# Weighting each expert slot where it is made and adding it to the stored residual by its scatter, in place of a last gather and sum

### What does this kernel compute?

```python
h = _layernorm(x, axis=-1) * (1 + ca) + sa
x = x + ga * attention(h)                  # 16 heads, window 64
h = _layernorm(x, axis=-1) * (1 + cb) + sb
logits = 30.0 * tanh(h @ w_gate / 30.0)
probs = softmax(logits)
weights = probs * mask_of_top_2(probs)     # 8 experts, 2 kept
for e in range(8):
    g = silu(h @ w1[e]) * (h @ w3[e])      # 256 -> 512
    out = out + g @ w2[e] * weights[:, e:e + 1]
x = x + gb * out                           # gb: one row of 256 for each batch of 1024 tokens
```

### What does the change do?

Each routed row carries, beside its 512 halves of data, the token's number and two weights, one for either batch, of which one is zero. From these and gb a slot forms a 128x256 factor (`row_gates`: ScalarE makes the first half of it, VectorE adds the second), and VectorE, in ScalarE's place, takes the down product out of PSUM times this factor. The residual rows are stored to `out` while the experts' weights are loaded, and the scatter adds to them in HBM; two scatters never overlap. `results`, the reading back and the sum are gone. Rows that only pad a slot go to 128 spare rows behind the output. The choice weights are formed one step earlier, before the rows are routed, and GpSimd writes them into the rows.

```diff
-ROW = 2 * E + 2
+ROW = 2 * E + 6
...
+            def store_x(H):
+
+                sp.wait_ge(s_y_done, 2 * H + 2)
+                sp.dma_start(out_v[:, H * HALF:(H + 1) * HALF, :], x_s[:, H * HALF:(H + 1) * HALF, :]
+                             ).then_inc(s_x_written, 16)
...
                 if not first:
-                    sp.wait_ge(s_y_written[a % 2], (i * 2 + a // 2 - 1) * 16)
-                sp.dma_start(x_rows[:, a, :], routed[bass.ds(row, P), :]).then_inc(s_slot_in[a], 16)
+                    sp.wait_ge(s_added, (i * 4 + a - 3) * 16)
+                sp.dma_start(x_rows[:, a, :].bitcast(f32), routed[bass.ds(row, P), :]).then_inc(s_slot_in[a], 16)
...
-            for n in range(PAIRS):
-                for k in range(TOPK):
-                    sp.dma_start(pair[:, n, k, :, :], res_v[:, k, 2 * n:2 * n + 2, :]).then_inc(s_pair_in[n], 16)
-            for n in range(PAIRS):
-                sp.wait_ge(s_summed_up, n + 1)
-                sp.dma_start(out_v[:, 2 * n:2 * n + 2, :], x_s[:, 2 * n:2 * n + 2, :]).then_inc(s_out_written, 16)
-            sp.wait_ge(s_out_written, 16 * PAIRS)
+            sp.wait_ge(s_added, SLOTS * 16)
+            sp.wait_ge(s_x_written, HALVES * 16)
+            sp.wait_ge(s_spare_written, 16)
...
-            def result(s, half, a, early):
-                act.wait_ge(s_down_ps, s + 1)
+            def first_gate(s, i, a, early):
+                act.wait_ge(s_slot_in[a], (i + 1) * 16)
                 if not early:
-                    act.wait_ge(s_y_written[a % 2], half * 16)
-                A(y_s[:, a % 2, :], o_ps[:, 0:E], ACT.Copy, scale=1 / W_SCALE).then_inc(s_y_out, 1)
+                    act.wait_ge(s_gate_row, s - 1)
+                A(row_gates[:, 0, a % 2, :], gates[:, 3, 0, :], ACT.Copy, scale=x_rows[:, a, 2 * E + 2:2 * E + 4].bitcast(f32)
+                  ).then_inc(s_gate_first, 1)
...
+            def result(s, a, early):
+                dve.wait_ge(s_down_ps, s + 1)
+                dve.wait_ge(s_gate_row, s + 1)
+                if not early:
+                    dve.wait_ge(s_added, (s - 1) * 16)
+                V.tensor_tensor(y_s[:, a % 2, :], o_ps[:, 0:E], row_gates[:, 1, a % 2, :], ALU.mult
+                                ).then_inc(s_y_out, 1)
...
                 V.tensor_copy(xT[:, a % 2, :], x_ps_h[:, 0:512]).then_inc(s_xT_done, 1)
                 if not head or a >= 1:
                     inner_lo(s - 1, a - 1)
+                if not head or a >= 2:
+                    result(s - 2, a - 2, head)
...
+                dve.wait_ge(s_gate_first, s + 1)
+                if not head or a >= 2:
+                    dve.wait_ge(s_y_out, s - 1)
+                S_(row_gates[:, 1, a % 2, :], gates[:, 3, 1, :], x_rows[:, a, 2 * E + 4:2 * E + 6].bitcast(f32),
+                   row_gates[:, 0, a % 2, :], ALU.mult, ALU.add).then_inc(s_gate_row, 1)
...
             def scatter(s, a):
                 pool.wait_ge(s_y_out, s + 1)
-                Q.indirect_dma_start(results,
-                                     bass.IndirectOffsetOnAxis(ap=x_rows[:, a, 2 * E:ROW].bitcast(u32), axis=0),
-                                     y_s[:, a % 2, :], None, bounds_check=TOPK * TOKENS - 1, oob_is_err=False
-                                     ).then_inc(s_y_written[s % 2], 16)
-
+                if s:
+                    pool.wait_ge(s_added, s * 16)
+                Q.indirect_dma_start(out,
+                                     bass.IndirectOffsetOnAxis(ap=x_rows[:, a, 2 * E:2 * E + 2].bitcast(u32), axis=0),
+                                     y_s[:, a % 2, :], None, compute_op=ALU.add).then_inc(s_added, 16)
...
             def set_places(h, c, rows):
                 pool.wait_ge(s_pay_lo, h + 1 + (rows is pay_again))
                 pool.wait_ge(s_placed, h + 1)
+                pool.wait_ge(s_weights, h + 1)
...
-                if (h := tail_at(k, 32)) is not None:
                     gate_weights(h)
```

More of the change, by code:

```diff
@@ L37 @@
 SLOTS = TOPK * TOKENS // P + NX - 1
-ROW = 2 * E + 2
-SKIP = TOPK * TOKENS
+ROW = 2 * E + 6
 HALVES = ALL // HALF
@@ L121, in layer_kernel @@
     X = mybir.AxisListType.X
-    routed = nc.dram_tensor("routed", [ROWS, ROW], f16).ap()
-    results = nc.dram_tensor("results", [TOPK * TOKENS, E], f32).ap()
+    routed = nc.dram_tensor("routed", [ROWS, ROW // 2], f32).ap()
     with ExitStack() as ctx:
@@ L218, in layer_kernel @@
         y_s = q_flat[:, 7168:8192].bitcast(f32).rearrange("p (a n) -> p a n", a=2)
+        row_gates = xn[:, :, :].rearrange("p t n -> p (t n)").rearrange("p (v a n) -> p v a n", v=2, a=2)
         xstage = hT[:, :, :, :].rearrange("p s c n -> p (s c n)").bitcast(f32)[:, 0:2048].rearrange(
@@ L242, in layer_kernel @@
         tiles_i = sb("tiles_i", [P, NX], i32)
-        PAIRS = ALL // 2
-        pair = region[:, 0:PAIRS * TOPK * 2 * E * 2].bitcast(f32).rearrange(
-            "p (a k t n) -> p a k t n", a=PAIRS, k=TOPK, t=2)
         def bank(name):
@@ L350, in layer_kernel @@
         s_y_out = sem("y_out")
[L351 to L354, removed]
+        s_gate_first = sem("gate_first")
+        s_gate_row = sem("gate_row")
+        s_weights = sem("weights")
+        s_spare_written = sem("spare_written")
+        s_x_written = sem("x_written")
+        s_added = sem("added")
         s_x_in = [sem(f"x_in{i}") for i in range(4)]
@@ L358, in layer_kernel @@
         s_slot_in = [sem(f"slot_in{i}") for i in range(4)]
-        s_y_written = [sem(f"y_written{i}") for i in range(2)]
-        s_pair_in = [sem(f"pair_in{i}") for i in range(PAIRS)]
         s_vals_crossed = [sem(f"vals_crossed{i}") for i in range(2)]
@@ L434, in _ @@
             sp.wait_ge(s_pool_ready, POOL_READY)
+            sp.dma_start(out[TOKENS:TOKENS + P, :], pad[:, 0:2 * E].bitcast(f32)).then_inc(s_spare_written, 16)
+            out_v = out[0:TOKENS, :].rearrange("(t p) n -> p t n", p=P)
+            def store_x(H):
+                sp.wait_ge(s_y_done, 2 * H + 2)
+                sp.dma_start(out_v[:, H * HALF:(H + 1) * HALF, :], x_s[:, H * HALF:(H + 1) * HALF, :]
+                             ).then_inc(s_x_written, 16)
             for H in range(HALVES):
@@ L445, in _ @@
                                  ).then_inc(s_vals_crossed[H % 2], 16)
+                if H:
+                    store_x(H - 1)
             sp.wait_ge(s_ring_filled, NTH[("q", UNITS - 1, 0)] + 1)
@@ L465, in _ @@
                 load_expert(n)
-            sp.dma_start(routed[UNUSED_ROW:UNUSED_ROW + P, :], pad[:, :]).then_inc(s_pads_written, 16)
+                if n == 18:
+                    store_x(HALVES - 1)
+            sp.dma_start(routed[UNUSED_ROW:UNUSED_ROW + P, :], pad[:, :].bitcast(f32)).then_inc(s_pads_written, 16)
             sp.wait_ge(s_rows_ready, 1)
@@ L470, in _ @@
                 row = nc.sync.value_load(counts_i[0:1, e:e + 1], min_val=0, max_val=ROWS - P)
-                sp.dma_start(routed[bass.ds(row, P), :], pad[:, :]).then_inc(s_pads_written, 16)
+                sp.dma_start(routed[bass.ds(row, P), :], pad[:, :].bitcast(f32)).then_inc(s_pads_written, 16)
             sp.wait_ge(s_routed_rows, HALVES * TOPK * HALF * 16)
@@ L922, in slot @@
                     inner_hi(s - 1, a - 1, head and a < 3)
-                if not head or a >= 2:
-                    result(s - 2, i * 2 + a // 2 - 1, a - 2, head)
+                first_gate(s, i, a, head and a < 2)
                 act.wait_ge(s_up_ps, s + 1)
@@ L937, in _ @@
                 slot(SLOTS // 4, a, False)
-            result(SLOTS - 2, (SLOTS - 2) // 2, SLOTS - 2, False)
             inner_hi(SLOTS - 1, SLOTS - 1, False)
[L940 to L947, removed]
         @block.vector
@@ L1009, in form_gates @@
                     V.tensor_copy(used_rows[:, :], base_s[:, :])
+                    V.tensor_scalar(gates_flat[:, 3, :], gates_flat[:, 3, :], 1 / W_SCALE, None, ALU.mult)
                     V.tensor_scalar(gates_flat[:, 2, :], gates_flat[:, 2, :], 1.0, None, ALU.add
@@ L1155, in gate_weights @@
                     link(V.tensor_reduce(gw[:, :], tmp[:, :, :], X, ALU.add))
-                    link(V.tensor_tensor(weight[:, k, HALF * h:HALF * (h + 1)], gw[:, :], ginv[:, :],
-                                          ALU.mult))
+                    last = V.tensor_tensor(weight[:, k, HALF * h:HALF * (h + 1)], gw[:, :], ginv[:, :],
+                                           ALU.mult)
+                    if k == 0:
+                        link(last)
+                last.then_inc(s_weights, 1)
             def placing(h):
@@ L1311, in _ @@
                 slot(SLOTS // 4, a, False)
+            result(SLOTS - 2, SLOTS - 2, False)
             inner_lo(SLOTS - 1, SLOTS - 1)
[L1314 to L1322, removed]
+            result(SLOTS - 1, SLOTS - 1, False)
         @block.gpsimd
@@ L1333, in _ @@
             pool.wait_ge(s_pool_ready, 5)
-            Q.memset(pad[:, 2 * E:ROW].bitcast(i32), SKIP).then_inc(s_pool_ready, 1)
+            pool.wait_ge(s_small_in, SMALL_IN)
```

(26 more changed lines are left out.)

### What does the profiler show before the change?

The page is one execution under the profiler, slowest core; times in us unless marked ns, Lnnn a source line. Parts: engine busy times, 40 slices in busy tenths (PEclk is TensorE's granted clock), DMA queues, the critical chain, the costliest instruction groups (busy, mean ns, idle before and its releaser), DMA issues.

```text
span 779.1 us, 13645 instructions
## 1 busy us (share of the span) xinstructions
PE 593.0 (76%) x4211; PEld 398.1 (51%) x4245; DVE 573.1 (74%) x945; ACT 447.6 (57%) x1095; POOL 416.4 (53%) x336
## 2 busy tenths in 40 slices
PE   3946998799896777898876897620599999999900
PEld 3423665466574555575554575420366666666600
DVE  5788999889989999989999977998333333333336
ACT  3757788788696667697665676663133333333331
POOL 1477678787586678588777662475022222222224
PEclk9978899999999999999998799855799999999975
DMA  8710020000010001110000035563111111111163
GB/s 327 229 42 1 1 55 1 1 1 1 13 36 1 1 15 41 24 33 1 1 28 29 1 109 190 167 222 104 55 49 51 53 52 48 53 52 52 45 189 134
DMA packets 35061, 48.93 MB, mean 63 GB/s; under 512 B 5309, under 2 KB 26175, under 8 KB 34752
## 3 DMA queue, kind: packets, MB, share of 16 engines
q1 hardware_dynamic: 31600, 39.85, 16.3%
q0 software_dynamic: 3408, 8.41, 3.0%
HBM read 32.63 MB, written 12.60 MB: 58 GB/s over the span
## 4 chain that ended last, share of the span: by engine, by line
DVE 35%; PE 33%; ACT 12%; issue 9%; POOL 3%; DMA 3%; SPq 3%; POOLq 0%; ACTq 0%; DVEq 0%
ACT exps L840 8%; DVE q_s L1112 6%; DVE neg_max L1174 4%; DVE arot L1079 3%; PE score L511 3%; PE o_ps L511 3%; PE o_ps L512 3%; PE o_ps L513 3%; PE t_ps L725 2%; PE score L512 2%; PE score L513 2%; PE y L511 2%; PE y L512 2%; PE y L513 2%; POOL routed L1351 2%
## 5 line engine op out<-in xcount | busy, mean ns | idle before, releaser
L840 ACT ACTIVATE exps<-score,neg_max 128x128 f32<-128x128 f32 x256 | 90.6, 367 | 102.6 <-DVE neg_max L1174 102.6
L1375 POOL TENSOR_TENSOR zrot<-zrot,sin_s 128x512 f32<-128x512 f32 x80 | 122.1, 1535 | 23.1 <-ACT zrot L818 23.1
L1366 POOL TENSOR_TENSOR probs<-exps,inv_sum 128x512 f32<-128x512 f32 x64 | 88.1, 1377 | 72.9 <-DVE inv_sum L1207 72.8
L1414 POOL DMA_INDIRECT results<-q_s,hT x39 | 38.4, 985 | 160.1 <-ACT q_s L917 160.1
L1361 POOL TENSOR_TENSOR arot<-arot,zrot 128x512 f32<-128x512 f32 x65 | 86.2, 1328 | 50.2 <-DVE arot L1079 48.9
L511 PE MATMUL ring<-hT,region 128*128 128x512 f16 x160 | 65.8, 411 | 55.8 <-DVE arot L1079 49.2
L672 PE MATMUL y<-region,att 128*128 128x256 f16 x768 | 100.6, 284 | 2.0 <-DVE att L1198 2.0
L672 PEld LDWEIGHTS y<-region,att 128*128 128x128 f16 x768 | 78.4, 102 | 14.5 <-DVE att L1198 2.3
L911 ACT ACTIVATE q_s<-t_ps 128x512 f16<-128x512 f32 x39 | 23.3, 597 | 103.0 <-PE t_ps L725 102.9
L1302 DVE SCALAR_TENSOR_TENSOR q_s<-y,q_s 128x512 f32<-128x512 f32 x39 | 27.0, 691 | 60.9 <-PE y L513 60.9
L1287 DVE TENSOR_TENSOR q_s<-t_ps,q_s 128x512 f16<-128x512 f32 x39 | 27.0, 692 | 60.6 <-ACT q_s L911 60.6
(11 more groups left out here) (205 smaller groups left out, 1705.1 us busy)
## 6 DMA issues: line engine op xcount, KB each, us to landing
hT<-routed SPq DMA_DIRECT2D x39, 128.5 KB, 2.0
region<-results SPq DMA_DIRECT2D x16, 256.0 KB, 5.7
region<-region SPq DMA_DIRECT2D x12, 256.0 KB, 4.3
stage<-in_w SPq DMA_DIRECT2D x6, 512.0 KB, 5.0
hT<-in_w SPq DMA_DIRECT2D x6, 512.0 KB, 5.3
arot<-in_w SPq DMA_DIRECT2D x6, 512.0 KB, 3.7
q_s<-in_w SPq DMA_DIRECT2D x6, 512.0 KB, 4.3
x_s<-in_x SPq DMA_DIRECT2D x4, 512.0 KB, 7.1
```

The lines of the kernel that those rows point to most:

```text
L840: last = A(exps[:, k % 2, j, :], score[k % 2][:, j * P:(j + 1) * P], ACT.Exp, bias=neg_max[:, k % 2, j:j + 1], accum_out=row_sum[:, k % 2, ...
L1366: Q.tensor_tensor(probs[:, k % 2], exps[:, k % 2], inv_sum[:, k % 2, :].unsqueeze(2).to_broadcast([P, 4, P]), ALU.mult).then_inc(s_normali ...
L1375: Q.tensor_tensor(z, z, sin_s[:, half * 512:(half + 1) * 512], ALU.mult).then_inc(s_turned, 1)
```

### How long did it take before?

| what | before |
|---|---|
| median of 3 runs | 778.37 us |
| profiled execution, its span | 779.1 us |
| TensorE busy, share of the span | 593.0 us, 76% |
| VectorE busy, share of the span | 573.1 us, 74% |
| TensorE busy, 650 to 700 us | 49.42 of 50.00 us, granted clock 1.00 |
| VectorE busy, 650 to 700 us | 17.84 of 50.00 us |
| TensorE busy, 750 to 779 us | 0.00 us |
| `routed` rows to SBUF, issue to landing (median of 39) | 2.0 us |
| `results` rows back to SBUF, issue to landing (median of 16) | 5.7 us |
| stores of `out`, issue to landing (median of 8) | 2.1 us |

### What was expected?

The prediction took two stretches to decide: the slots, where TensorE is full, and the tail behind the last scatter. Sum: 778.4 - 27 + 3.5 + 12 to 16, about 768 us, range 752 to 794; faster 0.66.

### Faster or slower?

The kernel now needs 3.4% more time.

The changed kernel took 804.71 us, the median of 4 runs (804.16 to 808.55), beside 779.54 us for the kernel before on the same chips (4 runs): a ratio of 1.0339, 95% interval 1.0311 to 1.0366. It became slower, and lies above the range forecast.

A forecast was written before the change was run, and what follows sets the result against it.

The forecast's parts named there:

- 27 us saved at the end: Behind the last scatter: reading rows back, summing and storing go; landing, addition and closing remain, end about 752 us.
- 3 to 4 lost ahead of the slots: Before the last routing: the weights' chain of small VectorE operations and four more short GpSimd operations, 3 to 4 us.
- 12 to 16 lost in the slots: In 39 slots: late product and slower landing exceed the room before the row load; 0.4 us a slot gives 16 us.
- that rule: Scatters follow one another: claimed to bind later than the buffer loop, only above about 4.3 us of landing.
- about 1.0 us before TensorE wanted them: Row load before the change: lands near 699.7, wanted at 700.7; VectorE's place takes 0.8 to 0.9 of this.
- 0.9 us over the plain write: Landing of the adding scatter: HBM row must be read first, 0.9 us more than the plain 2.4, a guess.
- half of it per slot: A buffer's turn spans four slots, two TensorE time, the rest fixed latency; excess lengthens each slot by half, 0.4 us.
- the strongest rival: Extra work in the slots; the forecast said VectorE's fits, with 17.84 of 50 us busy, and gave no separate chance.
- The way to the slower side that the forecast named: Addition lands 2 us or more later than a plain write: slots 5.7 us or longer, about 795 us; slower 0.25.

### Why was the prediction wrong?

The forecast was 768 us, faster; 804.7 was measured. Its sum was: 27 us saved at the end, 3 to 4 lost ahead of the slots, 12 to 16 lost in the slots. By the two traces, 24.0 us were saved behind the last slot's row transposes, 20.2 lost ahead of the first slot and 27.5 in the slots. The loss in the slots, 27.5 us, is the main cause of the slower kernel: with four row buffers the rows of a slot were loaded too late. The end was off by 3 us, the slots by some 13, the time ahead of them by some 17.

- **The end was right, nearly.** From the last scatter to the end there were 34.4 us before and 7.7 after: 26.7 saved. But the last two additions each wait for the landing of the one before, 4.4 us apart, so the last one starts 2.8 us after its product was ready. The forecast set that rule aside for all slots, and at the end it costs.

- **The slots: the waits were right, the price of being late was not.** The forecast saw that a buffer of rows is loaded again only when the addition that took its indices from it has landed, that rows landed about 1.0 us before TensorE wanted them, that VectorE, which takes the down product out of PSUM only behind a subtraction for the slot after (its low half), uses up most of this room and the slower landing the rest. It put the landing at 0.9 us over the plain write; it was 1.4 (3.8 against 2.4 us, 0.6 of it GpSimd's own time, 1.56 against 0.98). That its chain came out right all the same is luck: GpSimd starts the scatter 0.28 us behind the product instead of 0.78, which it did not have. From a slot's row transposes to the landing of the rows for the slot two on it had 8.3 us before and about 10.1 after, and the trace has 10.1 where TensorE had not just waited (transposes at 699.52, the scatter that follows from them at 703.62, 3.8 us of landing, 2.0 of load and 0.2 between).

  Then it priced an excess at half of it per slot, taking all of a buffer's turn but two slots of TensorE's time as fixed. That step failed, because the rest is not fixed. Behind row transposes that had just got their rows, the down product, TensorE's next, began 0.9 and 1.1 us after the transposes (693.92 to 694.83, 704.82 to 705.96), where it was 0.2 before, and 0.2 again with six buffers. That lies in the same chain and makes it 0.7 to 0.9 us longer. Two slots then took 10.9 us (693.92 to 704.82), 5.45 us a slot, where the forecast's chain gives 5.03 and TensorE's work alone 4.65.

  Between 600 and 780 us TensorE's matmuls lose 2.6 us to rows that have not landed and 14.8 us (9.8 and 5.0) to issue, time in which the trace shows nothing that TensorE waits for, in front of the down and up products; in the kernel before, 0.9 us to issue between 600 and 730. Why these products start late is open. Both begin with reading the expert's number from memory into a register; that this reading is hidden while TensorE's queue runs ahead and lies open once it has waited is argued from the program, not shown by a run.

- **That this loop is the main cause of the measured time is shown by three kernels.** With six row buffers in place of four and nothing else changed, the kernel took 773.6 us instead of 804.7, 31.1 us less, and 0.7% less than the kernel before (ratio 0.9926, 0.9905 to 0.9946); TensorE was then busy 40.00 of 40.00 us between 640 and 680. The loss takes two small delays together: with the addition left out of the scatter, the product still late, the kernel took 775.9 us; with the product taken out of PSUM before the low-half subtraction, the addition still there, 776.1 us (one run each). The additional work of VectorE and ScalarE, the strongest rival, is in all three of these kernels and costs little. The way to the slower side that the forecast named, a landing 2 us or more later than the plain write's, is not what happened: 1.4 us were enough.

- **A wait at the start was missed.** The change fills the index of the rows that only pad a slot from a table that arrives late, and this copy, which the diff as printed leaves out, stands on GpSimd ahead of the first normalization. That normalization's reciprocal root began at 23.8 us instead of 6.7. The forecast looked for costs at the end, in the slots and at the last routing, and put this wait at nothing, without asking what it stands in front of. With the copy moved to a later step the kernel took 794.1 us, 10.6 less, and the first slot began 12.5 us earlier.

- **The weights ahead of the routing were mis-sized.** The forecast had 3.5 us on the last routing's path. With the weights formed one step later again, and a constant in the rows, the kernel took 751.1 us where it took 762.1 with the copy moved and six row buffers alone: 11.0 us. It had counted one of four times that the chain runs. The three earlier ones stand in attention steps, where VectorE is nearly full (90.46 of 100 us between 300 and 400, with the copy moved and six buffers), and when the places of the last quarter's rows were written, 9.7 of the 10.5 us by which the first slot moved were already lost (540.6 against 530.9 us). How much of this is VectorE's time, how much GpSimd's one additional operation and how much TensorE's granted clock, which averaged 0.93 of its higher level with the weights ahead and 0.98 without between 200 and 300 us, no run sets apart.

The loss ahead of the first slot closes with these: 12.5 us for the wait and 10.5 for the weights are 23.0, the first slot was 20.2 us late; the kernel without either begins its slots at 549.8 us, 2.8 earlier than the kernel before, for which no run looked for a reason.

With the wait moved and six buffers, the kernel took 762.1 us (ratio 0.9772, 0.9729 to 0.9815). The end that the change removes was worth about what the forecast said; three waits that came with it took more.

### What carries over to other kernels?

When an operation in a ring of buffers gets slower or moves later on its engine, work out the room from its start to the next load's landing, and add up all delays that share that room. Once it is used up, count not only the lateness but also what the engine that waited loses in getting going again, since that lies in the same ring: here it was as large as the lateness itself. More buffers are cheaper than a sum that just fits. Read every new wait of a diff for what stands behind it on the same in-order engine, at the start of the program too. An operation that moves in a loop's body is paid at every pass, so count the passes before pricing it.

### What did the runs show of the hardware?

A scatter of 128 rows of 1 KB to HBM that adds cost GpSimd 1.56 us and landed 3.8 us after its issue. The plain one landed after 2.4 us; it cost GpSimd 0.98 us in the kernel before, and 0.96 with the same rows and the same order and only the addition left out. Additions of which each waits for the landing of the one before came 4.44 and 4.40 us apart (786.25, 790.69, 795.09).

The kernel lets no two additions overlap. The Trainium skill, "DMA: Bandwidth & Descriptors", section "Rules for kernel authors", says why such a wait stands there: an accumulating DMA reads its destination and writes it later, nothing holds the bytes in between, so where another DMA uses the same bytes it is to wait for the earlier one's semaphore. No run here left the wait out, so none shows what would be lost.

Behind a short wait of TensorE for its rows (up to 0.8 us) came gaps of up to 0.8 us in front of its next products, put down to issue (18 gaps with 9.8 us in front of the down products, 22 with 5.0 us in front of the up products, 600 to 780 us). With rows that had landed long before, in the kernel with six buffers, TensorE was busy 40.00 of 40.00 us.
